# A recommendation tower: another order of the steps of each macro, weights read to places of their own, more ids before the loop

**Trace summary.** The page is one execution under the profiler, slowest core; times in us unless marked ns, Lnnn a source line. Parts: engine busy times, 40 slices in busy tenths (PEclk is TensorE's granted clock), DMA queues, the critical chain, the costliest instruction groups (busy, mean ns, idle before and its releaser), DMA issues.

```text
span 391.2 us, 14346 instructions
## 1 busy us (share of the span) xinstructions
PE 335.7 (86%) x6231; PEld 312.3 (80%) x6231; DVE 254.7 (65%) x758; ACT 186.0 (48%) x269; POOL 267.6 (68%) x279
## 2 busy tenths in 40 slices
PE   0777598875299999899999999999999999999976
PEld 0666597765287998799888998899889987999875
DVE  4478899705641949566783969396929593875241
ACT  2245662463313664256534663377337642665252
POOL 5777778777777777777777777777777777770000
PEclk9878699995879999999999999999999999999999
DMA  6978683367522657354643665266526662540000
GB/s 157 209 203 227 149 154 103 96 185 142 125 68 57 203 100 129 86 186 101 118 111 104 182 111 125 69 211 117 125 59 214 114 130 64 198 109 14 6 2 0
DMA packets 35559, 47.58 MB, mean 122 GB/s; under 512 B 16959, under 2 KB 27735, under 8 KB 35497
## 3 DMA queue, kind: packets, MB, share of 16 engines
q1 hardware_dynamic: 26249, 28.83, 25.0%
q0 software_dynamic: 8704, 17.84, 24.0%
q10 hardware_dynamic: 544, 0.00, 0.1%
HBM read 37.46 MB, written 9.18 MB: 119 GB/s over the span
## 4 chain that ended last, share of the span: by engine, by line
PE 47%; DMA 21%; DVE 19%; SPq 7%; issue 4%; ACT 2%; DVEq 0%
DVE onehot L645 16%; PE dot_ps L437 11%; PE turned L410 9%; PE turned L412 8%; PE h_ps L466 6%; DMA work<-in_tbl_dram 6%; DMA idsb<-in_ids_t_dram 5%; SPq L276 4%; PE h_ps L467 4%; DMA gram<-work 4%; PE h_ps L468 4%; DMA before_weights<-in_tbl_dram 4%; DMA work<-in_W_top_dram 3%; PE turned L422 2%; PE h_ps L509 2%
## 5 line engine op out<-in xcount | busy, mean ns | idle before, releaser
L391 POOL DMA_INDIRECT emb<-in_tbl_dram,ids_sb x272 | 266.9, 981 | 84.3 <-issue 80.8
L645 DVE TENSOR_SCALAR onehot<-idsb,rowid 125x256 fp32r<-125x256 int32 x656 | 202.9, 383 | 60.6 <-DMA idsb<-in_ids_t_dram 39.1
L410 PE MATMUL turned<-onehot,tab_hi 125*128 125x256 f32 x656 | 177.7, 306 | 26.8 <-DVE tab_lo L623 15.4
L412 PE MATMUL turned<-onehot,tab_lo 125*128 125x256 f32 x656 | 169.5, 292 | 0.0
L410 PEld LDWEIGHTS turned<-onehot,tab_hi 125*128 125x128 f32 x656 | 131.3, 200 | 31.6 <-issue 19.4
L412 PEld LDWEIGHTS turned<-onehot,tab_lo 125*128 125x128 f32 x656 | 131.7, 201 | 0.0
L552 ACT COPY emb_t<-turned 128x512 f32<-128x512 f32 x64 | 81.3, 1281 | 0.0
L544 ACT COPY emb_t<-turned 128x256 f32<-128x256 f32 x75 | 51.6, 688 | 58.8 <-PE turned L412 58.8
L437 PE MATMUL dot_ps<-emb_t 128*27 128x27 f32 x4096 | 57.4, 193 | 5.4 <-issue 4.3
L437 PEld LDWEIGHTS dot_ps<-emb_t 128*27 128x27 f32 x4096 | 47.4, 105 | 17.3 <-issue 6.5
L422 PE MATMUL turned<-ident,emb 128*128 128x128 f32 x272 | 42.2, 278 | 6.3 <-DMA emb<-in_tbl_dram,ids_sb 3.2
(11 more groups left out here) (51 smaller groups left out, 195.5 us busy)
## 6 DMA issues: line engine op xcount, KB each, us to landing
idsb<-in_ids_t_dram SPq DMA_DIRECT2D x80, 125.0 KB
gram<-work SPq DMA_DIRECT2D x7, 864.0 KB
emb<-in_tbl_dram,ids_sb POOLq DMA_INDIRECT x272
gram<-work SPq DMA_DIRECT2D x7, 416.0 KB
work<-in_tbl_dram SPq DMA_DIRECT2D x6, 448.0 KB
work<-gram SPq DMA_DIRECT2D x77, 27.0 KB
before_weights<-in_tbl_dram SPq DMA_DIRECT2D x3, 448.0 KB
before_weights<-in_tbl_dram SPq DMA_DIRECT2D x1, 560.0 KB
```

The lines of the kernel that those rows point to most:

```text
L391: nc.gpsimd.indirect_dma_start(out=emb[:, tile, n, :], out_offset=None, in_=tables[f], in_offset=bass.IndirectOffsetOnAxis(ap=ids_sb[:, T ...
L410: nc.tensor.matmul(bank[:, 0:MACRO], tab_hi[0:RP, CHUNK0[n] + k, :], onehot[0:RP, c % RING, :], start=(k == 0), stop=False)
L412: nc.tensor.matmul(bank[:, 0:MACRO], tab_lo[0:RP, CHUNK0[n] + k, :], onehot[0:RP, c % RING, :], start=False, stop=(k == KTS[n] - 1)).then_ ...
L645: nc.vector.tensor_scalar(onehot[0:RP, c % RING, :], idsb[0:RP, u % NIDS, :], rowid[KTS[n]][0:RP, k:k + 1], None, ALU.is_equal).then_inc(o ...
```

**Starting point.**

- median of three runs: 394.18 us (391.65 to 395.62)
- profiled execution: 393.05 us, span 391.2 us
- PE busy: 335.7 us, 86%
- DVE, ACT, POOL busy: 254.7, 186.0, 267.6 us
- PE busy in 0:40, 40:90, 90:140: 21.15 of 40, 38.22 of 50, 38.96 of 50 us
- granted clock in these: 0.87, 0.92, 0.85
- PE busy in 180:220, 220:260, 260:300: 38.53, 39.26, 39.13 of 40 us each, clock 1.00

**Computes.**

```python
e = jnp.stack([tbl_0[ids[:, 0]], ..., tbl_26[ids[:, 26]]], axis=1)   # 2048 x 27 x 128
dot = jnp.einsum('bnd,bmd->bnm', e, e)
z = dot.reshape(2048, 27 * 27)[:, lower_triangle]                    # 2048 x 351
h = jnp.concatenate([z, dense_ctx], axis=1)                          # 2048 x 367
h = jnp.maximum(h @ W_top1 + b_top1, 0.0)                            # 512 wide
h = jnp.maximum(h @ W_top2 + b_top2, 0.0)                            # 256 wide
y = h @ W_top3                                                       # 1 wide
```

**Patch.** The step list is built from four shorter lists. From macro 1 on the four batches of rows of tile 1 leave the stage of the units, and stand between the products of tile 0 and the layers of the macro before. The first product of a macro now comes ahead of the first layer. All parts of the weights get places of their own in the memory that the first layer's results take later, and all are read before macro 0's dots are written; so are the ids of all units of macro 1 and the first three of macro 2.

```diff
-    BODY = [("H", 0), ("D", 0, 0, 0), ("H", 1), "E", ("C",), ("D", 0, 0, 1), ("H", 2), "E", ("D", 0, 1, 0), ("H", 3), "E", ("D", 0, 1, 1),
-            ("D", 1, 0, 0), ("G", 0), "E", ("D", 1, 0, 1), ("G", 1), "E", ("D", 1, 1, 0), ("S",), ("D", 1, 1, 1),
-            "U", "R", "U", "R", "U", "R", "U", "R", "U", "R", "U", "U", "R", ("Z",), "U", "R", "U", "R", "U", "R"]
+    FIRST_D = [("D", 0, 0, 0), "E", ("D", 0, 0, 1), "E", ("D", 0, 1, 0), "E", ("D", 0, 1, 1), ("D", 1, 0, 0), "E", ("D", 1, 0, 1), "E",
+               ("D", 1, 1, 0), ("D", 1, 1, 1)]
+    UNITS_ROWS = ["U", "R", "U", "R", "U", "R", "U", "R", "U", "R", "U", "U", ("Z",), "U", "U", "U"]
+
+    PRODUCTS = [("D", 0, 0, 0), ("H", 0), ("D", 0, 0, 1), ("C",), ("R", 1, 0), ("H", 1), ("D", 0, 1, 0), ("H", 2), ("R", 1, 1), ("D", 0, 1, 1),
+                ("H", 3), ("R", 1, 2), ("G", 0), ("R", 1, 3), ("D", 1, 0, 0), ("G", 1), ("D", 1, 0, 1), ("S",), ("D", 1, 1, 0), ("D", 1, 1, 1)]
+
+    PRODUCTS_LAST = [("D", 0, 0, 0), ("H", 0), ("D", 0, 0, 1), ("R", 1, 0), ("H", 1), ("D", 0, 1, 0), ("H", 2), ("R", 1, 1), ("D", 0, 1, 1),
+                     ("H", 3), ("R", 1, 2), ("G", 0), ("G", 1), ("S",), ("R", 1, 3),
+                     ("D", 1, 0, 0), ("D", 1, 0, 1), ("D", 1, 1, 0), ("D", 1, 1, 1)]
...
-    for mm in range(NM + 1):
-        STEPS += steps_of([x for x in BODY if mm < NM or x[0] in "HGS"], mm)
-    at = STEPS.index(("Z", NM - 1))
-    STEPS[at:at + 1] = [("T", n) for n in range((NF + 3) // 4)] + [("P", c) for c in range(len(ZC))]
-    STEPS = [x for x in STEPS if x not in (("C", 0), ("C", NM - 1))]
+    STEPS += steps_of(FIRST_D, 0)
+    for mm in range(NM - 1):
+        STEPS += steps_of(UNITS_ROWS, mm) + steps_of(PRODUCTS if mm < NM - 2 else PRODUCTS_LAST, mm + 1)
+    STEPS += [("T", n) for n in range((NF + 3) // 4)] + [("P", c) for c in range(len(ZC))]
+    STEPS += steps_of([x for x in PRODUCTS if x[0] in "HGS"], NM)
...
+        with nc.sbuf_tensor("before_layers", [P, H1C * 2 * MACRO], fp32) as held:
+            raw_weights = [held[:, 2 * H2 * n:2 * H2 * (n + 1)] for n in range(H1C * MACRO // H2)]
...
-        stage = sb("stage", [P, 2, 2 * H2], fp32)
...
-        parts = [work[:, H2_AT:H2_AT + 2 * H2], stage[:, 0, :], stage[:, 1, :]]
+        parts = [work[:, H2_AT:H2_AT + 2 * H2]] + raw_weights
...
             def load_weights(n):
-
-                if n < 3:
+                if n == 0:
+
                     sp.wait_ge(lo_done, NO)
-                else:
-                    sp.wait_ge(w_lo_done, n - 2)
...
-            for n in range(3):
+            for n in range(NW):
                 load_weights(n)
+
+            ids_upto(UNIT[1, EARLY - 1] + NIDS)
             for m in range(NM - 1):
                 products(m)
                 pairs(m)
                 if m > 0:
                     send(m - 1)
                 for n in range(EARLY if m == 0 else 0, NO):
-                    if m == 0 and 3 <= n - EARLY + 2 < NW:
-                        load_weights(n - EARLY + 2)
```

More of the change, by code:

```diff
@@ L171, in dlrm_tower @@
         gram = [nc.dram_tensor(f"gram{n}", [P, BB * G], fp32).ap() for n in range(2)]
-        parts = [work[:, H2_AT:H2_AT + 2 * H2], stage[:, 0, :], stage[:, 1, :]]
+        parts = [work[:, H2_AT:H2_AT + 2 * H2]] + raw_weights
         W_PARTS = [(parts[c][0:w, 0:H1], w1_hi[0:w, c, :], w1_lo[0:w, c, :], w_top1[c * P:c * P + w, :]) for c, (_, w) in enumerate(ZC)]
-        W_PARTS += [(parts[c // 2], w2_hi[:, c:c + 2, :].rearrange("p c h -> p (c h)"), w2_lo[:, c:c + 2, :].rearrange("p c h -> p (c h)"),
+        W_PARTS += [(parts[NZ + c // 2], w2_hi[:, c:c + 2, :].rearrange("p c h -> p (c h)"), w2_lo[:, c:c + 2, :].rearrange("p c h -> p (c h)"),
                      w_top2[c * P:(c + 2) * P, :].rearrange("(c p) h -> p c h", p=P)) for c in range(0, H1C, 2)]
```

**Effect.** New time over old: 1.054, so slower.

The kernel after takes 415.81 us (median of four runs, 412.09 to 416.28), the kernel before 394.9 us beside it (391.65 to 399.0). The ratio is 1.054, with a 95% interval of 1.044 to 1.064: slower. The forecast was 397 us, 386 to 406.

The account below looks back on a forecast made before the run. The prediction took PE to bound the kernel. About 8 us gained in macro 1 against 11 us of new waits over seven macros gave 397 us, with a range of 386 to 406.

Parts of the forecast that it names:

- PE sets the time, and from macro 2 on it hardly waits: Whole kernel: PE bounds the time; its two long waits, 7.25 and 7.78 us, are both in macro 1.
- Macro 1 gains about 8 us, with the first layer at 100 us: Macro 1: early weights and ids start the first layer at 100 us instead of 108.5, a gain of about 8 us.
- 0.8 us behind the last unit, 1.5 us behind the last rows: Each macro: first product waits about 0.8 us for the last unit's copy, tile 1's first product about 1.5 us.
- Costs up to 1 us more: Stage of the units, which had to wait for ids: losing the rows that filled it costs up to 1 us more.
- The 0.4 us of waits for the first layer's low part go: Each macro: PE's waits for the first layer's low part, about 0.4 us per macro, disappear.
- in macros where PE has slack some of this hides; I take 1.6 us each: Seven macros with new waits: PE's slack hides some, leaving 1.6 us each, 11 us in all.

**Why the kernel became slower, and where the prediction went wrong.**

The main cause is that the new step order makes PE wait in every macro at places where it did not wait before, of two kinds; a macro took 45.1 us instead of 41.0. First, the product that needs a copy by ScalarE now stands directly behind what is copied, twice in a macro: PE waits 0.75 us behind the last unit and 1.25 us behind the last batch of rows, 14.4 us in the whole run. With one layer piece put into each of these gaps the kernel took 400.1 us instead of 415.8. (The same edit also removed a wait of 0.49 us per macro in front of the second layer.) Second, the stage of the units lost the four batches of rows that used to run while SyncE was still busy with the pair reads and could not send the ids of the last two units. With ten buffers for ids instead of eight, and nothing else changed, it took 403.2 us. With both it took 390.8 us, against 393.7 us of the kernel before in the same runs: ratio 0.986 (0.976 to 0.995).

Point by point:

- **PE sets the time, and from macro 2 on it hardly waits: half right.** Between 130 and 340 us the kernel before had 1.0 us of waits for onehots and 1.1 us for ScalarE's copies. Smaller ones do not show there: with ids never late the stage of the units would have been about 1.4 us shorter in each macro (an estimate from the run with both cures, 21.7 us plus 1.4 us of rows, against 24.5). And it was not PE alone. In all runs with all 272 gathers GpSimd sends them from 3 us until 351 to 354 us, whether the span is 389 or 414 us. One comes every 1.25 us, so 34 of them take 42.5 us (43.7 to 44.1 with the few long ones), against a mean period of 41.0 us of PE's macros 2 to 7. The prediction never looked at this pace. POOL's row shows 68% busy, which looks like room, but of the 124 us left 81 are the 0.30 us between two gathers, and 39 lie behind the last one.
- **Macro 1 gains about 8 us, with the first layer at 100 us: the right mechanism and size up to there.** The first layer started at 101.8 us instead of 108.5, behind the last part of the weights as described, 11.3 us behind the pair values as forecast; but these came at 90.45 us and not at 88.67. Macro 1 ended 3.3 us earlier than before, since its products already pay the new waits. In the old order the same early reads brought the end of macro 1 7.0 us forward, and yet the kernel took 395.0 us, ratio 0.999: in the profile the six macros behind it lost 5.1 us of the gain again to waits for gathered rows, which GpSimd did not send faster. With four gathers fewer in each macro the same order took 385.9 us. With the rows of tile 1 behind the products of tile 0 PE of the kernel after no longer waits for rows past 39 us; with them back between the units it waited 7.2 us in macro 1. That, too, the prediction missed.
- **0.8 us behind the last unit, 1.5 us behind the last rows: right** (0.75 and 1.25 us, in each of the macros).
- **"Costs up to 1 us more" for the stage of the units: nearly right.** The stage took 25.1 us against 24.5, although 1.4 us of rows had left it (four batches at about 0.35 us each). Of these 2.0 us, 0.75 are the wait behind the last unit, and about 1.25 are later onehots. In one macro PE waited 1.46 us before the second last unit, whose ids land at 186.6 us, and 0.72 us before the last one, whose onehots VectorE makes behind the split. Ten buffers bring the stage down to 22.6 us, so late ids held it for 2.5 us, of which the kernel before had paid about 1.4 already.
- **The 0.4 us of waits for the first layer's low part go: wrong.** The old ones, of 0.40 to 0.72 us in front of the third piece of the first layer, went. But a wait of 0.49 us now stood in front of the second layer in each macro, because only one batch of rows stands between it and the first layer, where two products had stood.
- **The step that failed: "in macros where PE has slack some of this hides; I take 1.6 us each".** Measured were 4.1 us. The prediction's own terms came to 2.9 us (0.8 + 1.5 + 1.0 - 0.4), and it cut them by nearly half for a slack that PE, at 38.5 to 39.3 us busy of 40, did not have. The same terms measured about 3.3 us (0.75, 1.25, 1.25, and nothing back for the low part). The rest is about 0.5 us more of "issue", idle time in which the profile shows nothing that PE waits for, and some 0.2 us because a batch of rows takes about 0.4 us where it stands now instead of 0.35. For both the prediction had no term.

Seven macros at 2.9 us and the 8 us of macro 1 would have given 407 us. The rest of the gap to 415.8 us is the 1.2 us more in each of the later macros, some 2 us less gain in macro 1, and a slower end (taken from the profiled executions, whose spans lie 23.2 us apart). There the part behind the last product took 18.4 us instead of 16.6. The granted clock was 0.77 between 385 and 400 us, where the kernel before had 1.00 from 370 to 391. It fell at about 391.7 us; in the 6 us before PE had waited 0.56 and 1.25 us for ScalarE, and it had been idle under "issue" since 390.4 us. The kernel with ten buffers alone kept these waits, and its end, too, was slower: 20.7 us at a clock of 0.78. In the six other kernels the end took 16.6 us at 1.00. So the low clock goes with the uncovered copies in these profiles, one of each kernel; that they cause it was not tested.

The Trainium skill says on its page "DMA: Bandwidth & Descriptors" (section "Anatomy of one DMA — SWDGE (gpsimd) path") that the DMA engines do not wait on semaphores, and that any such wait is taken by the sequencer that issues the transfer, before it sends it. The trace agrees: in the kernel after SyncE's queue stood still for 3.9 us until the write of the dots had landed, then issued its 15 pair reads from 176.20 us on, and the first of the later ids only at 182.24 us, although no id depends on a pair.

**What to carry to other kernels.**

When engines run one list of steps in order, look at each consumer's distance from its producer in that list: a product right behind the copy that it needs waits for it in every round, and one independent piece of work in between removes the wait. Before moving work out of a stage, ask what ends that stage; if it is a transfer and not the engine, the work that leaves does not shorten that stage by its own length, and costs its full time in the place where it goes. And read an engine's pace from the distance between its instructions, not from its busy share: a second engine near the same period decides whether a repair elsewhere shows in the time.

**What the runs showed of the hardware.**

GpSimd's gathers of 128 rows came every 1.25 us (0.94 us and 0.30 us of issue), all through the run, and some took longer (2.87 us at 99.42 us in the kernel before, up to 4.87 us in other runs); their last start stayed within 351 to 354 us while the span ranged from 389 to 414 us. In the products' stage PE is idle for up to 3 us of a macro with no releaser ("issue"; 3.1 us in macro 2 of the kernel with ten buffers and both copies covered), often inside the groups of products that follow each other at its end. No records are missing there (all 4096 of these products are in the trace), and the kernel has no wait inside such a group; what it is was not isolated.
